# Layer 0 experts in longer bursts, and context keys in four steps instead of two

## What was changed

In layer 0, one item of the side list now holds a pair of experts with the second matmul of the previous expert between their first matmuls, and that of the even expert behind them; the last expert's second matmul stands by itself. The keys are made in four steps of 512, 512, 512 and 65 columns, placed from 0.02 to 0.22 of the round, where there were two of 1024 and 577 columns from 0.02 to 0.20.

```diff
-COST = {... "KC": 1.6, ...}
+COST = {... "KC": 0.8, ...}
...
     def keys(self, l, p):
         out = []
-        for c, (k0, kn) in enumerate(spans(SK, 2 * BANK)):
+        for c, (k0, kn) in enumerate(spans(SK, BANK)):
             step = self.put("kl", "KC", "ctx", l=l, c=c, k0=k0, kn=kn, p=p)
...
         if l == 0:
             for e in range(0, count, 2):
-                out.append(self.hidden(l, p, e) + self.hidden(l, p, e + 1))
+                piece = self.hidden(l, p, e)
+                if e:
+                    piece += self.expert_out(l, p, e - 1)
+                    piece += self.load_expert(l, e + 1, 1)
+                piece += self.hidden(l, p, e + 1)
                 for one in (e, e + 1):
-                    out += self.load_expert(l, one + 2, 0) if one + 2 < count else []
-                for one in (e, e + 1):
-                    out += self.expert_out(l, p, one)
-                    out += self.load_expert(l, one + 2, 1) if one + 2 < count else []
+                    piece += self.load_expert(l, one + 2, 0) if one + 2 < count else []
+                piece += self.expert_out(l, p, e)
+                piece += self.load_expert(l, e + 2, 1) if e + 2 < count else []
+                out.append(piece)
+            out += self.expert_out(l, p, count - 1)
...
-        side += [(0.02, 0.2, plan.keys(l, p)), (0.2, 0.6, plan.values(l, p)),
+        side += [(0.02, 0.22, plan.keys(l, p)), (0.2, 0.6, plan.values(l, p)),
...
         elif x.kind == "KC":
             if "ctx" in x.of:
                 pe.wait_ge(M["ctx_loaded"], 16 * nth(x.of["ctx"]))
-            for k0, kn in spans(x.kn, BANK):
-                last = pe.matmul(tile[:, k0:k0 + kn], T["w_key"][:, x.l, :], T["ctxT"][:, x.k0 + k0:x.k0 + k0 + kn],
-                                 start=True, stop=True)
-            last.then_inc(M["d_made"], 1)
+            pe.matmul(tile[:, 0:x.kn], T["w_key"][:, x.l, :], T["ctxT"][:, x.k0:x.k0 + x.kn], start=True,
+                      stop=True).then_inc(M["d_made"], 1)
```

More of the change, by code:

```diff
@@ L104 @@
     led: bool = False
-COST = {"SC": 0.2, "WV": 0.42, "MC": 0.1, "MS": 0.8, "SS": 0.35, "WS": 0.85, "QP": 1.75, "KC": 1.6, "VC": 1.4,
+COST = {"SC": 0.2, "WV": 0.42, "MC": 0.1, "MS": 0.8, "SS": 0.35, "WS": 0.85, "QP": 1.75, "KC": 0.8, "VC": 1.4,
         "EF": 0.87, "ES": 1.8, "OT": 0.9, "OPT": 0.45, "OPM": 0.3, "XT": 0.45, "EBT": 0.3, "EBM": 0.3, "RT": 0.2,
```

## The program it belongs to

```
# cross attention, both layers (layer 0: biases, no mask)
K = ctx @ wk + bk;  V = ctx @ wv + bv            # ctx: 1601 x 128
a = softmax(Q @ K.T / sqrt(8));  o = a @ V
# experts of layer 0
h  = gelu(einsum('td,edf->etf', xf, w1) + b1)    # 8 experts, 128 -> 512
eo = einsum('etf,efd->etd', h, w2) + b2          # 512 -> 128
out = einsum('etd,te->td', eo, combine)
```

## Where the time went without the edit

| what | value |
|---|---|
| time, median of 3 runs | 5566.38 us (5562.17 to 5570.94) |
| profiled execution | 5549.74 us, span 5548.4 us |
| TensorE (PE) busy | 4914.7 us, 89% |
| VectorE (DVE) busy | 3498.6 us, 63% |
| ScalarE (ACT) busy | 2777.4 us, 50% |
| GpSimd (POOL) busy | 639.7 us, 12% |
| mean granted TensorE clock | 0.944 of full speed |

### One profiled run, no edit

The page is one execution under the profiler, slowest core; times in us unless marked ns, Lnnn a source line. Parts: engine busy times, 40 slices in busy tenths (PEclk is TensorE's granted clock), DMA queues, the critical chain, the costliest instruction groups (busy, mean ns, idle before and its releaser), DMA issues.

```text
span 5548.4 us, 101033 instructions
## 1 busy us (share of the span) xinstructions
PE 4914.7 (89%) x40898; PEld 2764.1 (50%) x41312; DVE 3498.6 (63%) x6335; ACT 2777.4 (50%) x5505; POOL 639.7 (12%) x660
## 2 busy tenths in 40 slices
PE   5888888888888888888899999999999999999999
PEld 2455444555544445554455445554455445554456
DVE  4666666655566666566556666666666666666664
ACT  1565555556555555565354444444444444444444
POOL 1111111110111111111110101010110101000100
PEclk7899999999999999998799999999999999999999
DMA  2112112222221122222222222222222222222221
GB/s 58 33 45 54 44 41 49 57 53 49 52 49 40 44 57 53 57 48 72 48 73 65 74 61 72 77 68 60 72 73 64 76 62 74 72 69 61 71 48 63
DMA packets 167977, 326.98 MB, mean 59 GB/s; under 512 B 25656, under 2 KB 76624, under 8 KB 167520
## 3 DMA queue, kind: packets, MB, share of 16 engines
q1 hardware_dynamic: 167520, 320.49, 23.4%
HBM read 237.40 MB, written 4.19 MB: 44 GB/s over the span
## 4 chain that ended last, share of the span: by engine, by line
PE 42%; DVE 4%; ACT 3%; issue 2%; POOL 1%; DVEq 0%
PE a L657 7%; PE sums L695 7%; PE a L665 6%; PE d L771 6%; PE a L759 5%; PE d L679 3%; DVE d L810 2%; ACT probs_c L966 1%; PE d L733 1%; PE d L580 1%; PE a L607 1%; PE d L727 1%; PE a L640 1%; PE d L600 1%; PE d L613 1%
## 5 line engine op out<-in xcount | busy, mean ns | idle before, releaser
L966 ACT ACTIVATE probs_c<-a 128x512 f32<-128x512 f32 (+1 forms) x3584 | 1833.1, 563 | 2196.1 <-PE a L665 2193.6
L803 DVE TENSOR_REDUCE chunk_max<-d 128x2 f32<-128x808 f32 x1024 | 1005.6, 998 | 562.6 <-PE d L679 557.7
L810 DVE CUSTOM_DVE_ANT_0 d<-d,mcross_q 128x808 f32<-128x808 f32 x1024 | 1023.0, 1012 | 498.0 <-PE d L679 494.9
L695 PE MATMUL sums<-probs_c,vc 128*32 128x256 f32 x13312 | 1111.7, 407 | 13.0 <-PEq L1233 12.8
L665 PE MATMUL a<-qc,kc 25*128 25x256 f32 (+1 forms) x6656 | 926.5, 338 | 184.7 <-ACT probs_c L966 148.5
L679 PE MATMUL d<-kc,qc 24*128 24x404 f32 x4096 | 1065.7, 429 | 26.7 <-DVE vc L871 9.0
L665 PEld LDWEIGHTS a<-qc,kc 25*128 25x128 f32 (+1 forms) x6656 | 544.1, 186 | 873.7 <-issue 410.2
L771 PE MATMUL d<-w_back,hidden 128*128 128x128 f32 x4352 | 602.3, 296 | 35.3 <-DVE chunk_max L810 26.7
L771 PEld LDWEIGHTS d<-w_back,hidden 128*128 128x128 f32 x4352 | 554.2, 206 | 93.4 <-DVE chunk_max L810 36.3
L759 PE MATMUL a<-xT_e,w_in 128*128 128x256 f32 x2176 | 534.2, 390 | 19.6 <-ACT hidden L985 19.6
L657 PE MATMUL a<-mcross_k,ident_b 128*128 128x512 bf16 (+1 forms) x1507 | 482.2, 375 | 60.8 <-ACT probs_c L966 27.2
(11 more groups left out here) (157 smaller groups left out, 4424.0 us busy)
## 6 DMA issues: line engine op xcount, KB each, us to landing
w_in<-in_experts SPq DMA_DIRECT2D x272, 256.0 KB, 2.8
w_back<-in_experts SPq DMA_DIRECT2D x272, 256.0 KB, 3.0
kc<-k_hi SPq DMA_DIRECT2D x1024, 50.0 KB
ctxT<-in_ctxT SPq DMA_DIRECT2D x32, 800.5 KB, 5.7
kc<-k_lo SPq DMA_DIRECT2D x512, 50.0 KB
mask_words<-in_mcross SPq DMA_DIRECT2D x32, 800.5 KB
mask_words<-in_mcrossT SPq DMA_DIRECT2D x32, 768.0 KB
out_x<-xe SPq DMA_DIRECT2D x32, 128.0 KB, 1.8
```

The source lines that it names most:

```text
L695: last = pe.matmul(acc[HP * j:HP * j + HP, :], T["vc"][x.p][0:x.kn, v0:v0 + HP], probs_of(T, x)[0:x.kn, j, half:half + S], start=x.j == 0, ...
L803: done = dve.tensor_reduce(T["chunk_max"][:, x.g % 2, x.i, x.j:x.j + 2, x.c], tile[:].rearrange("p (h n) -> p h n", h=2)[:, :, 0:CHUNK], A ...
L810: done = dve.tensor_tensor_reduce(both, both, mask, 1.0, -3e38, ALU.add, ALU.max, T["chunk_max"][:, x.g % 2, x.i, x.j, x.c:x.c + 1])
L966: act.activation(probs_of(T, x)[0:x.kn, x.j, 0:n], tile[0:x.kn, 0:n], ACT.Exp, scale=SCALE).then_inc(M["a_read"], 1)
```

## A guess before measuring

The prediction took TensorE (89% busy) to bound the kernel. Experts -17, delay at the first key step +38 and +32, shorter later key steps -30 gave +23 us, about 5589 from 5566; it predicted 5585 us, 5525 to 5640.

## On the chip

Change in run time: +4.2%.

The changed kernel takes 5794.96 us (median of 9 runs, 5772.69 to 5825.83) where the kernel before, measured beside it, takes 5562.03 us (median of 10): ratio 1.0424, 95% interval 1.0401 to 1.0448. It is slower by 233 us.

What follows compares the result with a forecast made beforehand.

Steps and rivals of the forecast that it cites:

- The side: Whole kernel: slower was given a chance of 0.50, within 0.2% 0.20, faster 0.30.
- the sum: Whole kernel: -17 +38 +32 -30 = +23 us, about 5589 us from 5566.
- VectorE blocks for about 5 us in layer 0: First key step of a round: VectorE may write k_hi only after the previous keys' last moves land, about 5 us blocked.
- TensorE ends up 2 to 3 us later per round in layer 0 and about 2 us in layer 1: After the earlier first key step: TensorE delayed over 15 and 16 rounds, about +38 and +32 us.
- The shorter later key steps save 30 us: Second half of the keys: 512-column steps hold a "d" tile about half as long, -30 us.
- The experts save 17 us: Layer 0 expert bursts: second matmuls between the pairs remove nearly all 17.7 us of TensorE's Gelu waits, -17 us.
- the waits for the exp mostly stay: After an expert burst: exp still reloads its table, so most of the 138.9 us of waits on probs_c stays.
- The strongest way to the other side: Round start: stall replaces existing idle time and costs nothing, Gelu and k_lo savings stand, about 5525 us; faster had 0.30.

## Afterwards

### Why the prediction was wrong

The prediction had 5585 us (5525 to 5640), with slower the likeliest side at 0.50; measured were 5795 us against 5562 us. The side and the stall behind it were right; the size was a tenth of what came, because the lower clock had no term in the sum and the four short steps stood in it as a gain.

The main cause of the outcome is the new place of the first key step of a round (the matmul whose result VectorE splits into k_hi and k_lo), at 0.045 of the round instead of 0.065. VectorE must wait there until the last moves of the previous keys have landed (144.7 us in 29 rounds, before 16.7 us in 12), a PSUM tile stays held, and TensorE stands still for up to 5 us and then runs part of the round at 1.2 GHz instead of 2.4 GHz. Moving the two key steps of the kernel before to that place, and nothing else, made it slower by 3.5% (5765 us). Giving the changed kernel a second buffer for k_hi and k_lo, which takes away the wait and leaves the order, brought it from 5795 to 5608 us. Moving its first step back to 0.065, with the three others from there to 0.205, brought it to 5533 us.

The loss does not lie where the wait does. The profiled executions, split at the eighteenth of the 32 first key writes (2708.7 us in the kernel before; up to it the rounds are mostly of layer 0, behind it of layer 1), against the kernel before:

| kernel | up to the split, us | behind it, us |
|---|---|---|
| the whole change | +52 | +192 |
| the keys alone (experts as before) | +181 | +203 |
| the place alone (two key steps) | +145 | +51 |
| the whole change, wait for the moves taken away | -55 | +142 |
| the whole change, first key step back at 0.065 | -62 | +40 |
| the experts alone | -54 | +24 |

Each entry is one execution; the whole change gave +86 and +169 in another one. In the first half the wait explains everything: without it the change is as fast there as with the experts alone. In the second half it explains about 50 of the 192 us. Some 100 us more come only with four steps at the early place and stay without the wait; they are mostly longer matmuls in stretches at the lower clock, and what sets these off is open. The second half also moves by some 20 us where its steps are unchanged (the experts alone, +24).

Point by point:

- *VectorE blocks for about 5 us in layer 0, and in layer 1 as long as the moves take to land.* Right: 5.6 us on average in 15 layer 0 rounds and 4.4 us in 14 of layer 1, and 3.62 us from the last issue to the write in layer 1 where 3.66 us were forecast.
- *TensorE ends up 2 to 3 us later per round in layer 0 and about 2 us in layer 1, +70 us in all.* This is the first step that failed. With the place alone moved, a round took 10.2 us more in layer 0 and 3.4 us more in layer 1, 196 us in the profiled execution. In layer 0 TensorE's idle time grew by 3.3 us per round, not far from the forecast; the other 7.1 us are the same matmuls at a lower clock (0.89 instead of 0.94 over the round), a cost for which the sum had no term. In layer 1 the clock stayed at 0.98 and the stall itself was the cost, 4.6 us more idle time per round where 2 were forecast. In the whole change the clock weighs more: TensorE's busy time for the same matmuls rose by 212 us and its idle time by 32 us. In one layer 1 round of the changed kernel the granted clock is 1.00 before the stall and 0.54 in the 6 us that begin in its last part, and eight transposes take 1.97 us instead of 1.09. The Trainium skill, "TensorE: Matmul & The Clock Gate", "Part 1: The HAM clock gate", says that the clock depends on how busy TensorE has been and is halved after it was idle. The 0.54 around the end of a stall of 3.63 us agrees; the next point shows the lower clock where TensorE was busy nearly all the time.
- *The shorter later key steps save 30 us.* This is the second step that failed, and its sign was wrong. At the early place, with the experts as before, four steps (5927 us) were slower than two (5765 us); the two were measured on different chips, as ratios 1.056 (1.042 to 1.070) and 1.035 (1.030 to 1.041). At the old place, with the new experts, four steps took 5533 us and two took 5504 us, which is too near to call. In layer 1 the four steps at the early place come with one more stretch at 1.2 GHz, of some 14 to 20 us (14 in a usual round of 191 us). It stays in all but one round (183.5 to 191.7 us against 177.5) when the wait for the moves is taken away, and TensorE is 5.67 to 6.00 us busy in every 6 us of it. Ahead of it stand small gaps (4.92 of 6 us busy, longest 0.79 us), not a long one. Such stretches also come, in fewer rounds, with the first step at 0.065 and with the experts alone changed. Why the early place makes them so frequent was not settled.
- *The experts save 17 us, and the waits for the exp mostly stay, because it must still reload its table after the burst.* The Gelu waits went as forecast (19.6 us, to nothing), but with the experts alone changed the kernel took 5504 us, 58 us less than the 5562 us of before (ratio 0.981, 0.968 to 0.994, against the kernel before beside it). The reload stayed, but it went out of TensorE's way. The trace shows it starting as soon as the last Gelu is done, so it ran behind the second matmul that now closes the item; the waits for the exp fell from 148.5 to 99.0 us. The forecast priced the new places of the second matmuls at 0. The Trainium skill, "ScalarE: Activation LUTs", under "What ACT_TABLE_LOAD costs", gives 1283 ns for the load, which is the 1.28 us seen here, and 1380 ns of drain besides, which is not: in the kernel before, the last Gelu ends at 1021.42, the load runs from 1021.44 to 1022.72, and the first exp starts at 1022.74.
- *The strongest way to the other side, about 5525 us with the stall free.* With the first key step back at its old place the change does come to 5533 us. But the stall was not free: without it, in the same order, the kernel took 187 us less.

The sum as the runs give it, in medians: 5562, experts -58, four key steps at the old place +29, the earlier place without the wait +75, the wait for the moves +187, is 5795 us. The 5562 and 5795 us were measured apart from the others, beside which the kernel before had a median of 5597 us, so each term is uncertain by tens of microseconds. The +29 is within the spread of the runs, and the terms are not independent: with the experts of before the keys cost 365 us (5927 us), with the new ones 291.

### What to carry to other kernels

Before a step is moved earlier in a program order, look for the cross-engine waits that it carries, and compare its new time with the time at which the awaited event really lands, here a DMA that lands 3.6 us after the last issue. A stall of TensorE in an otherwise full kernel can cost more than its length, because of a stretch at 1.2 GHz behind it (in layer 0 here 3.3 us of idle time brought 7.1 us of longer matmuls, in layer 1 none): compare busy time for an equal number of matmuls and the granted clock, not only idle time. Split the loss by stage before a cause is named: the same edit can lose by a wait in one stage and by the clock in another. Work that needs nothing from the other function is best put right behind the last use of an activation table, so that the next table load runs behind it.

### What the runs showed that was not expected

TensorE can run for about 20 us at 1.2 GHz while it is busy nearly all the time (three slices in a row with 5.67, 6.00 and 6.00 us of 6 busy at a granted clock of 0.50), with no gap over 0.8 us just ahead of it. It need not come in every round of the same order: with the wait for the moves taken away, the same 1360 matmuls of a layer 1 round, with the same 9.4 us of idle time, took 177.4 us at a clock of 1.00 in one round and 191.6 us at 0.91 in another. With the experts of layer 0 alone changed, the steps of the layer 1 rounds are those of the kernel before, and two of these rounds still took 187 us where 177.5 was usual.

The table load of ScalarE is not held back by the wait of the activation that needs it: it began 0.02 us after the last Gelu (1007.09 against 1007.07), 1.4 us before the first scores matmul of the next beat was even issued (1008.48).
